# A scan written out in full, with its stores issued by POOL instead of SyncE

## The chip, the cores and the metric
The kernel runs on one core of one Trainium2 chip. The metric is device time in microseconds (us); lower is better. The engines are TensorE (PE), VectorE (DVE), ScalarE (ACT), GpSimd (POOL) and SyncE (SP), each with its own stream of instructions; they meet through semaphores. A core has 16 DMA engines.

## The reference
One "metaformer" layer on `x` of 16 images x 128 channels x 64 x 64 (float32). The part that the change touches is the recurrence at its end; what goes before gives `t` (the tokens) and `Wx`.

```python
x = x + conv(layer_norm_over_channels(x))      # 3x3 convolution with three weight sets, quantized
t = x.reshape(16, 128, 4096).transpose(0, 2, 1)
Wx = layer_norm(t) @ W.T                       # then batch statistics: scale and shift per channel
Wx = (Wx - mean) * rsqrt(var + 1e-5) * gamma + beta
def step(yt, wx_t):
    yt = sigmoid(wx_t + yt @ V.T)
    return (yt, yt)
_, ys = scan(step, zeros, Wx over the 4096 tokens)
out = t + ys
```

## The kernel before
**First stage.** 32 units of two slabs each go through normalization, convolution, quantization and the product with W. It ends at about 1516 us of the span and is the same in both kernels. It leaves `t` and `Wx` in two scratch tensors in device memory, and has prefetched the first windows of the scan.

**The scan.** The 4096 tokens of an image are cut into K = 32 chunks that run side by side, each started by 12 warm-up steps, so that 128 steps remain. A step works on 16 images x 32 chunks = 512 columns, in four groups of 128. For each group TensorE multiplies by V (L3510, two matmul records), VectorE adds the scaled Wx from SBUF to the PSUM result (L3442), and ScalarE applies bias and sigmoid (L3409) and writes y. The groups hide each other's latencies.

**Windows and rounds.** Eight steps are a window (WIN = 8), four windows a round (RING = 4), and there are ROUNDS = 4 rounds: 16 windows, here named (r,u). A window of t, of Wx or of the output is 2048 KB. SBUF has four slots for wx and four for t, slot u for window (r,u); y has two. POOL adds y to t in place, in two halves of four steps (L3387), and raises `added`; the t slot is then stored to `out`, and only when that store has landed can t of the next round be loaded into the slot. ScalarE may not start a window before the window two earlier has been added. The last two Wx windows of the sweep are kept in SBUF from the first stage, so wx(3,2) and wx(3,3) are not loaded. Of the last window, VectorE adds the last two steps (L3472), and SyncE stores it in two halves (L3319).

**The queue.** SyncE issues every DMA, in an order written out by hand. In `round_and_loads` it does, for each u: wait until VectorE has used wx(r,u) (`z_used`, L3305), load wx(r+1,u) (L3295); wait for `added`, store window (r,u) (L3312); wait for the landing of store (r,u-1), load t(r+1,u-1) (L3299). After the fourth window it waits for that store too and loads t(r+1,3).

**Loops.** VectorE runs rounds 0 to 2 as a loop (L3459) and round 3 as straight code; POOL likewise; TensorE runs round 0 straight and 1 to 3 as a loop; ScalarE loops over all four; SyncE loops over rounds 0 and 1.

**After the sweep** the ends of the chunks are compared with those of the warm-up; were the difference too large, further sweeps would run (`if_again`, with a loop register as `v`). The first sweep has `v` = 0.

Of the kernel before, what the change touches and what calls it, by code (L numbers as in the profile page):

```python
# [18 lines left out]
RING = 4  # L19
# [3176 lines left out]
class Scan:  # L3196


    def __init__(self, nc, stack, out, windows, affine, banks, ident, wx_buf):
# [6 lines left out]
        ROUNDS = STEPS // (WIN * RING)  # L3206
# [3 lines left out]
        kept, t_w, wx_w, y_w = windows.chip["kept"], windows.chip["t"], windows.chip["wx"], windows.y  # L3210
# [10 lines left out]
        def sem(name):  # L3221
            return stack.enter_context(nc.semaphore(name))
# [9 lines left out]
        last_y = y_w[:, 1, :, WIN - 1, :]  # L3232
        zp = [[banks[2 * g + n] for n in range(2)] for g in range(GROUPS)]

        stored = [sem(f"stored{n}") for n in range(RING)]
        stored_last = sem("stored_last")
        vt, scale, shift = affine.vt, affine.scale, affine.shift
        vy_ready = [sem(f"vy_ready{g}") for g in range(GROUPS)]
# [2 lines left out]
        added, start_ready = sem("added"), sem("start_ready")  # L3241
# [4 lines left out]
        ADDED_CREDIT = 2  # L3246

        def steps_before(v, r, u):
            return (v * ROUNDS + r) * (RING * WIN) + WARM_STEPS + u * WIN

        def windows_before(v, r, u):
            return (v * ROUNDS + r) * RING + u
# [9 lines left out]
            return bank[:, 0:GI * K].rearrange("p (b k) -> p b k", k=K)  # L3262

        def rounds(eng, v, do_round):
            with eng.Fori(0, ROUNDS) as r:
                do_round(v, r)

        def if_again(eng, sweep, after=None):

            eng.wait_ge(again_ready, 1)  # L3270
            with eng.If(eng.value_load(again[0:1, 0:1], min_val=0, max_val=1) > 0):
                with eng.Fori(1, K) as v:
                    sweep(v)
                if after is not None:
                    after()
# [12 lines left out]
        def sync(sp):  # L3288
            def window(view, s, u):
                if isinstance(s, int):  # L3290
                    return view[s, u].rearrange("c b n -> c (b n)")
                return view[bass.ds(s, 1), u].rearrange("a c b n -> (a c) (b n)")

            def load_wx(s, u):
                sp.dma_start(wx_w[u][:, :, :, :].rearrange("c b j k -> c (b j k)"), window(windows.dram["wx"], s, u))\  # L3295
                    .then_inc(wx_in[u], 16)

            def load_t(s, u):
                sp.dma_start(t_w[u].rearrange("c b j k -> c (b j k)"), window(windows.dram["t"], s, u))\  # L3299
                    .then_inc(t_in[u], 16)  # L3300

            def z_used(v, r, u):

                for g in range(GROUPS):
                    sp.wait_ge(z_ready[g], steps_before(v, r, u) + WIN)  # L3305

            def store(v, r, u):

                sp.wait_ge(added, windows_before(v, r, u) + 1 + ADDED_CREDIT)
                w = r * RING + u  # L3310
                dst = out[w] if isinstance(r, int) else out[bass.ds(w, 1)].rearrange("a c n -> (a c) n")
                sp.dma_start(dst, t_w[u].rearrange("c b j k -> c (b j k)")).then_inc(stored[u], 16)  # L3312

            def store_last(v):

                for half in range(2):
                    sp.wait_ge(added_late, v * GROUPS + 2 * half + 2)
                    imgs = slice(half * IMAGES // 2, (half + 1) * IMAGES // 2)
                    sp.dma_start(out[ROUNDS * RING - 1].rearrange("c (b n) -> c b n", b=IMAGES)[:, imgs],  # L3319
                                 t_w[RING - 1].rearrange("c b j k -> c b (j k)")[:, imgs])\  # L3320
                        .then_inc(stored_last if half else stored[RING - 1], 16)

            def round_and_loads(v, r, wx_slots):

                for u in range(RING):
                    if u < wx_slots:
                        z_used(v, r, u)
                        load_wx(r + 1, u)
                    store(v, r, u)
                    if u:  # L3330
                        sp.wait_ge(stored[u - 1], (v * ROUNDS + r + 1) * 16)
                        load_t(r + 1, u - 1)
                sp.wait_ge(stored[RING - 1], (v * ROUNDS + r + 1) * 16)
                load_t(r + 1, RING - 1)

            def sweep(v):
                with sp.Fori(0, ROUNDS - 2) as r:
                    round_and_loads(v, r, RING)
                round_and_loads(v, ROUNDS - 2, KEPT_FROM)
                for u in range(RING - 1):  # L3340
                    store(v, ROUNDS - 1, u)
                store_last(v)

            for u in range(RING):
                if not wx_extra[u]:
                    load_wx(0, u)
                if not t_extra[u]:
                    load_t(0, u)
            sweep(0)

            def all_stored(sweeps):
                for u in range(RING):
                    sp.wait_ge(stored[u], sweeps * ROUNDS * 16)
                sp.wait_ge(stored_last, sweeps * 16)

            all_stored(1)

            def again_sweep(v):

                for u in range(RING):  # L3360
                    sp.wait_ge(stored[u], v * (ROUNDS * 16))
                for u in range(RING):
                    load_wx(0, u)
                    if u == RING - 1:
                        sp.wait_ge(stored_last, v * 16)
                    load_t(0, u)
                sweep(v)

            def again_sweeps():
                all_stored(K)  # L3370

            if_again(sp, again_sweep, again_sweeps)

        def gpsimd(pool):
            pool.sem_inc(added, ADDED_CREDIT)

            def do_round(v, r):
# [12 lines left out]
            def sweep(v):  # L3390
                with pool.Fori(0, ROUNDS - 1) as r:
                    do_round(v, r)
# [38 lines left out]
        def vector(dve):  # L3431
# [20 lines left out]
            def do_window(v, r, u):  # L3452

                loads = v * (ROUNDS if u < KEPT_FROM else ROUNDS - 1) + r + 1
                dve.wait_ge(wx_in[u], loads * 16 + wx_extra[u])
                window(wx_w[u], steps_before(v, r, u))

            def wx_rounds(v):
                with dve.Fori(0, ROUNDS - 1) as r:  # L3459
                    for u in range(RING):  # L3460
                        do_window(v, r, u)
# [28 lines left out]
        def tensor(pe):  # L3490
# [24 lines left out]

            def do_round(v, r):
                for u in range(RING):
                    window(u % 2, steps_before(v, r, u), 0, isinstance(r, int) and u == 0)

            def sweep(v):  # L3520
                do_round(v, 0)
                with pe.Fori(1, ROUNDS) as r:
                    do_round(v, r)

            sweep(0)

# [53 lines left out]
```

## Time and profile before
| | us |
|---|---|
| median of 3 runs | 1756.69 (1756.57 to 1757.05) |
| the profiled execution | 1755.01 |
| its span (first to last instruction) | 1753.2 |
| TensorE matmul busy | 1612.4 (92%) |
| VectorE busy | 1416.5 (81%) |
| POOL busy | 1320.5 (75%) |
| ScalarE busy | 1256.1 (72%) |
| mean DMA rate over the span | 137 GB/s |

Busy shares are means over both stages, and the scan is only the last 237 us of the span. To read it, one goes from the slices to the stretches of the scan, and then to the chain of waits, which follows the work that ended last back in time. "issue" in it is time in which an engine waited for nothing that the profile shows. A wait for several semaphores is put down to the one that came last by the profile.

### The profile page before, as it was taken

What the parts mean: (1) busy time and instruction counts of PE and PEld (TensorE: products, weight loads), DVE (VectorE), ACT (ScalarE), POOL (GpSimd) and SP (SyncE); (2) the same over time, 40 slices, a digit from 0 to 9 for tenths busy, and PEclk for the clock granted to TensorE, in tenths of its full rate; (3) what the DMA queues carried; (4) which work ended last, traced back from release to release, by engine and by line L of the source; (5) the groups of instructions that cost most, each with busy time, mean ns of one, the idle gap of its engine ahead of it and who ended that gap; (6) DMA issues with size and microseconds to landing.
All of it is one profiled execution on the core that took longest, in us unless ns stands there. A gap on an engine that the chain in (4) does not pass through costs nothing.

```text
span 1753.2 us, 31772 instructions
## 1 busy us (share of the span) xinstructions
PE 1612.4 (92%) x8880; PEld 952.9 (54%) x8880; DVE 1416.5 (81%) x4029; ACT 1256.1 (72%) x2826; POOL 1320.5 (75%) x914
## 2 busy tenths in 40 slices
PE   1389999999999999999999999999999999798895
PEld 0134555555555555555555555554555555687774
DVE  8789987888788878887888788888787666797785
ACT  5476887777777777777777777777776555697785
POOL 5659988888888888888888888877788612076656
PEclk9999999999999999999999999999999999898997
DMA  4012343232323222222223222232222136879998
GB/s 156 1 62 83 97 131 99 97 97 88 103 95 102 87 98 97 98 96 97 97 97 98 97 97 97 97 108 85 97 73 85 61 105 244 341 288 407 414 391 333
DMA packets 95566, 240.78 MB, mean 137 GB/s; under 512 B 5776, under 2 KB 72464, under 8 KB 88848
## 3 DMA queue, kind: packets, MB, share of 16 engines
q1 hardware_dynamic: 95376, 238.57, 37.8%
q8 instruction: 79, 1.29, 0.3%
q14 instruction: 111, 0.91, 0.2%
HBM read 137.63 MB, written 100.66 MB: 136 GB/s over the span
## 4 chain that ended last, share of the span: by engine, by line
PE 83%; issue 6%; DVE 5%; ACT 3%; POOL 2%; DMA 0%; DVEq 0%; ACTq 0%; SPq 0%; POOLq 0%
PE bank L2618 60%; PE bank L3510 9%; PE bank L2599 6%; PE bank L2587 3%; PE bank L2606 3%; PE bank L2568 1%; ACT arena L764 1%; DVE st_x L1569 1%; POOL arena L3387 1%; DVE arena L1679 0%; DVE nm_x L1588 0%; ACT side L3409 0%; POOL arena L504 0%; DVE st_t L1704 0%; POOL arena L575 0%
## 5 line engine op out<-in xcount | busy, mean ns | idle before, releaser
L2618 PE MATMUL bank<-arena,side 128*128 128x512 f16 x2592 | 601.5, 385 | 38.4 <-DVE side L1558 28.5
L2618 PE MATMUL bank<-side 128*128 128x512 f16 x2592 | 598.1, 383 | 4.3 <-ACT arena L831 3.1
L2618 PEld LDWEIGHTS bank<-arena,side 128*128 128x128 f16 x2592 | 252.4, 98 | 324.6 <-issue 37.6
L2618 PEld LDWEIGHTS bank<-side 128*128 128x128 f16 x2592 | 252.2, 98 | 284.5 <-ACT arena L831 3.6
L581 POOL TENSOR_TENSOR arena<-arena 128x1024 f32<-128x1024 f32 x62 | 148.7, 2406 | 124.8 <-ACT arena L854 124.7
L867 ACT ACTIVATE arena<-bank,rs_t 128x128 f32<-128x128 f32 x512 | 146.0, 373 | 108.6 <-issue 51.3
L3510 PE MATMUL bank<-side,vt 128*128 128x128 f32 x1112 | 195.8, 327 | 26.1 <-ACT side L3409 23.6
L764 ACT ACTIVATE arena<-arena,nm_x,rk_x 128x128 int16<-128x128 f32 x512 | 203.7, 492 | 10.1 <-DVE nm_x L1588 6.4
L3409 ACT ACTIVATE side<-z,shift 128x128 f32<-128x128 f32 x560 | 187.7, 395 | 31.9 <-DVE z L3442 19.3
L3510 PEld LDWEIGHTS bank<-side,vt 128*128 128x128 f32 x1112 | 171.1, 200 | 50.8 <-ACT side L3409 33.6
L3387 POOL TENSOR_TENSOR arena<-arena,side 128x2048 f32<-128x2048 f32 (+1 forms) x32 | 142.5, 4464 | 62.1 <-ACT side L3409 47.2
L537 POOL TENSOR_TENSOR arena<-arena 128x896 f32<-128x896 f32 (+1 forms) x58 | 179.8, 3099 | 4.3 <-DVE arena L1604 4.3
L575 POOL TENSOR_TENSOR side<-arena,side 128x448 f16<-128x448 f32 (+1 forms) x96 | 122.7, 1303 | 61.0 <-ACT side L805 60.9
L1704 DVE BATCH_NORM_STATS2 st_t<-bank 128x6 f32<-128x128 f32 x512 | 113.6, 284 | 65.6 <-PE bank L2587 64.8
L575 POOL TENSOR_TENSOR arena<-arena 128x448 f16<-128x448 f32 (+1 forms) x96 | 123.9, 1314 | 40.4 <-ACT arena L805 40.1
L3442 DVE SCALAR_TENSOR_TENSOR z<-arena,scale,bank 128x128 f32<-128x128 f32 x368 | 116.4, 347 | 38.0 <-issue 16.3
L2599 PEld LDWEIGHTS bank<-wct,arena 128*128 128x128 f32 x1024 | 134.3, 194 | 21.1 <-issue 3.0
L2599 PE MATMUL bank<-wct,arena 128*128 128x128 f32 x1024 | 136.6, 277 | 2.4 <-ACT arena L867 2.4
L876 ACT ACTIVATE arena<-bank 128x512 f32<-128x512 f32 x128 | 77.1, 602 | 62.2 <-PE bank L2606 59.6
L1679 DVE TENSOR_SCALAR arena<-arena 128x2048 int16<-128x2048 int16 x96 | 104.8, 1094 | 20.0 <-ACT arena L837 10.5
L844 ACT ACTIVATE arena<-arena,cs_col 128x1024 int16<-128x1024 f32 x96 | 110.8, 1154 | 2.1 <-DVE arena L1664 2.0
L1569 DVE BATCH_NORM_STATS2 st_x<-arena 128x6 f32<-128x128 f32 x512 | 104.6, 276 | 3.2 <-DMA arena<-in_x_tok 3.2
(132 smaller groups left out, 2704.3 us busy)
## 6 DMA issues: line engine op xcount, KB each, us to landing
arena<-in_x_tok SPq DMA_DIRECT2D x64, 512.0 KB, 3.5
arena<-in_x SPq DMA_DIRECT2D x64, 512.0 KB, 4.7
t_scratch<-arena SPq DMA_DIRECT2D x64, 512.0 KB, 3.3
wx_scratch<-arena SPq DMA_DIRECT2D x64, 512.0 KB, 2.9
arena<-t_scratch SPq DMA_DIRECT2D x15, 2048.0 KB, 14.6
out<-arena SPq DMA_DIRECT2D x15, 2048.0 KB, 19.4
arena<-wx_scratch SPq DMA_DIRECT2D x6, 2048.0 KB, 15.4
side<-wx_scratch SPq DMA_DIRECT2D x4, 2048.0 KB, 20.9
```

The lines of the kernel that those rows point to most:

```text
L537: nc.gpsimd.tensor_tensor(D[:, 0:n * 4 * K], wide[:, first + 2 * K:first + 2 * K + n * 4 * K], wide[:, first:first + n * 4 * K], ALU.subtr ...
L575: nc.gpsimd.tensor_tensor(L[u.image][there], F[here], H[u.image][there], ALU.subtract)\
L581: nc.gpsimd.tensor_tensor(t_buf[:, h, :], t_buf[:, h, :], x_buf[:, h, :], ALU.add)\
L764: last = nc.scalar.activation(q[:, tile_cols(k)], x_tok_of(u, h)[:, tile_cols(k)], ACT.Identity, bias=nm_x[:, h, k:k + 1], scale=rk_x[:, h ...
L867: last = nc.scalar.activation(wn[:, t, k, :], w_bank(u, t)[:, tile_cols(k)], ACT.Copy, scale=rs_t[:, 2 * h + t, k:k + 1])
L1569: last = nc.vector.bn_stats(st_x[:, h, k, :], x_tok_of(u, h)[:, tile_cols(k)])
L2599: last = nc.tensor.matmul(w_bank(u, t)[:, tile_cols(k)], t_cols(h, t, k), wct[:, :], start=True, stop=True)
L2618: ins = nc.tensor.matmul(by_k(bank[u.pair(k)][:, :]), weights[:, c, g, tap, :], data, start=first and n == 0, stop=n == 3 * TAPS - 1, skip ...
L3387: last = nc.gpsimd.tensor_tensor(tt, tt, yy, ALU.add)
L3409: nc.scalar.activation(y_w[:, slot, g * GI:(g + 1) * GI, jj, :], z[:, g, jj % 2, :, :], ACT.Sigmoid, bias=shift[:, 0:1]).then_inc(y_ready[ ...
L3442: nc.vector.scalar_tensor_tensor(out=z[:, g, jj % 2, :, :], in0=wx[:, g * GI:(g + 1) * GI, jj, :], scalar=scale[:, 0:1], in1=cols(zp[g][jj ...
L3510: nc.tensor.matmul(cols(zp[g][jj % 2]), vt[:, :], prev_y(slot, jj, g), start=True, stop=True)\
```

## The change
It does two things, both for the first sweep alone.

- Every engine's loop over the rounds of sweep 0 is written out, so that no engine jumps back in it. Further sweeps keep their loops. The branch `isinstance(v, int)` tells the two apart.
- POOL issues the stores of the first fifteen windows itself, on its own DMA queue. Behind the second half of its add it waits for its own `added`, then issues the store, which raises a new semaphore `stored_first[u]`. SyncE keeps all the loads and the two halves of the last window, and waits for `stored_first[u - 1]` before it loads t into a slot. At the end SyncE waits for the new semaphores and raises `stored[u]` four times by what the loop of further sweeps expects.

```diff
         def rounds(eng, v, do_round):
-            with eng.Fori(0, ROUNDS) as r:
-                do_round(v, r)
+            if isinstance(v, int):
+                for r in range(ROUNDS):
+                    do_round(v, r)
+            else:
+                with eng.Fori(0, ROUNDS) as r:
+                    do_round(v, r)
...
+            def t_stored(v, r, u):
+                if isinstance(v, int):
+                    sp.wait_ge(stored_first[u], (r + 1) * 16)
+                else:
+                    sp.wait_ge(stored[u], (v * ROUNDS + r + 1) * 16)
...
                     if u < wx_slots:
                         z_used(v, r, u)
                         load_wx(r + 1, u)
-                    store(v, r, u)
+                    if not isinstance(v, int):
+                        store(v, r, u)
                     if u:
-                        sp.wait_ge(stored[u - 1], (v * ROUNDS + r + 1) * 16)
+                        t_stored(v, r, u - 1)
                         load_t(r + 1, u - 1)
-                sp.wait_ge(stored[RING - 1], (v * ROUNDS + r + 1) * 16)
+                t_stored(v, r, RING - 1)
                 load_t(r + 1, RING - 1)
...
-            all_stored(1)
+            for u in range(RING):
+                sp.wait_ge(stored_first[u], (ROUNDS - 1 if u == RING - 1 else ROUNDS) * 16)
+            sp.wait_ge(stored_half, 16)
+            sp.wait_ge(stored_last, 16)
+
+            for u in range(RING):
+                sp.sem_inc(stored[u], ROUNDS * 16)
...
                     last.then_inc(added, 1)
+                    if isinstance(v, int) and not last_window:
+
+                        pool.wait_ge(added, windows_before(v, r, u) + 1 + ADDED_CREDIT)
+                        pool.dma_start(out[r * RING + u], t_w[u].rearrange("c b j k -> c (b j k)"))\
+                            .then_inc(stored_first[u], 16)
```

The loops of `sweep` on SyncE, POOL and TensorE and of `wx_rounds` on VectorE are written out in the same way as `rounds` above.

## Rows read from the trace of the kernel before
**Rows 1.** The page's slices of the span: matmul and DMA busy tenths.
```profile
PE   1389999999999999999999999999999999798895
...
DMA  4012343232323222222223222232222136879998
```
**Rows 2.** The chain that ended last: start, duration, what.
```profile
1533.42 0.22 PE bank L3506 x2
...
1577.72 0.06 DVEq L3459
1577.78 6.32 issue
```
**Rows 3.** VectorE's timeline: start, duration, operation, count, idle time before it.
```profile
1584.42 1.12 DVE L3442 SCALAR_TENSOR_TENSOR z<-arena,scale,bank 128x128 f32<-128x128 f32 x4 [6.43 <-issue]
...
1589.15 1.12 DVE L3442 SCALAR_TENSOR_TENSOR z<-arena,scale,bank 128x128 f32<-128x128 f32 x4 [1.86 <-issue]
...
1637.25 1.12 DVE L3442 SCALAR_TENSOR_TENSOR z<-arena,scale,bank 128x128 f32<-128x128 f32 x4 [5.85 <-issue]
...
1642.25 1.12 DVE L3442 SCALAR_TENSOR_TENSOR z<-arena,scale,bank 128x128 f32<-128x128 f32 x4 [2.13 <-issue]
```
**Rows 4.** Stretches; last come granted clock, DMA share and GB/s.
```profile
1546.00:1662.00 116.00, 100.79 (x576) 88.12 (x575) 90.89 (x288) 96.44 (x288) 81.44 (x18) 0.91 1.00 409
1662.00:1670.00 8.00, 8.00 (x49) 6.96 (x48) 7.28 (x24) 7.60 (x25) 4.54 (x1) 1.00 0.52 183
1670.00:1718.00 48.00, 41.08 (x237) 35.79 (x236) 36.43 (x119) 38.51 (x119) 30.86 (x7) 0.93 1.01 421
1718.00:1722.00 4.00, 4.00 (x25) 3.45 (x25) 3.74 (x13) 3.94 (x13) 4.00 (x2) 1.00 0.69 221
```
**Rows 5.** POOL's timeline in the scan, same columns as rows 3.
```profile
1534.41 0.61 POOL L3398 COPY ends<-side 128x512 f32<-128x512 f32 x1 [59.41 <-ACT side L3409]
1540.39 4.54 POOL L3387 TENSOR_TENSOR arena<-arena,side 128x2048 f32<-128x2048 f32 x1 [5.36 <-ACT side L3409]
1545.83 4.55 POOL L3387 TENSOR_TENSOR arena<-arena,side 128x2048 f32<-128x2048 f32 x1 [0.91 <-ACT side L3409]
...
1651.38 4.53 POOL L3387 TENSOR_TENSOR arena<-arena,side 128x2048 f32<-128x2048 f32 x1 [0.91 <-ACT side L3409]
...
1703.59 8.97 POOL L3387 TENSOR_TENSOR arena<-arena,side 128x2048 f32<-128x2048 f32 x2 [13.33 <-DMA arena<-t_scratch]
...
1723.85 15.80 POOL L3387 TENSOR_TENSOR arena<-arena,side 128x2048 f32<-128x2048 f32 x4 [0.68 <-ACT side L3409]
```
**Rows 6.** The lines of the stores, L3312 and L3319: issues and landings.
```profile
DMA to landing us min/median/max: 7.5/19.4/30.4
...
L3319 SPq DMA_DIRECT2D out<-arena x2: 332/332/333, 1740.5 to 1741.1; - x2
...
DMA to landing us min/median/max: 7.7/9.0/10.3
```
**Rows 7.** SyncE's timeline: issues of single DMAs (first wx load, late stores and t).
```profile
1545.47 0.35 SPq L3295 DMA_DIRECT2D arena<-wx_scratch  x1
...
1668.15 0.42 SPq L3312 DMA_DIRECT2D out<-arena  x1
...
1688.95 0.33 SPq L3299 DMA_DIRECT2D arena<-t_scratch  x1
1689.32 0.67 SPq L3312 DMA_DIRECT2D out<-arena  x1
```
**Rows 8.** TensorE's timeline, the longest stretch without a gap.
```profile
1643.08 63.41 PE L3510 MATMUL bank<-side,vt 128*128 128x128 f32 x370 [1.59 <-ACT side L3409]
```
**Rows 9.** SyncE's waits in the scan: us in total, times, longest.
```profile
SPq L3299 <- DMA out<-arena: 111.1, 10, 19.2
...
SPq L3312 <- POOL arena L3387: 36.9, 9, 9.3
```
**Rows 10.** The line of the wx loads, L3295: from issue to landing.
```profile
DMA to landing us min/median/max: 7.6/17.2/26.3
```

More of the change, by code:

```diff
@@ L3233, in __init__ @@
         zp = [[banks[2 * g + n] for n in range(2)] for g in range(GROUPS)]
+        stored_first = [sem(f"stored_first{n}") for n in range(RING)]
         stored = [sem(f"stored{n}") for n in range(RING)]
+        stored_half = sem("stored_half")
         stored_last = sem("stored_last")
@@ L3320, in store_last @@
                                  t_w[RING - 1].rearrange("c b j k -> c b (j k)")[:, imgs])\
-                        .then_inc(stored_last if half else stored[RING - 1], 16)
+                        .then_inc(stored_last if half else stored[RING - 1] if not isinstance(v, int) else stored_half, 16)
+            def t_stored(v, r, u):
[3 more added lines that the diff above has]
+                    sp.wait_ge(stored[u], (v * ROUNDS + r + 1) * 16)
             def round_and_loads(v, r, wx_slots):
@@ L3328, in round_and_loads @@
                         load_wx(r + 1, u)
-                    store(v, r, u)
+                    if not isinstance(v, int):
+                        store(v, r, u)
                     if u:
-                        sp.wait_ge(stored[u - 1], (v * ROUNDS + r + 1) * 16)
+                        t_stored(v, r, u - 1)
                         load_t(r + 1, u - 1)
-                sp.wait_ge(stored[RING - 1], (v * ROUNDS + r + 1) * 16)
+                t_stored(v, r, RING - 1)
                 load_t(r + 1, RING - 1)
             def sweep(v):
-                with sp.Fori(0, ROUNDS - 2) as r:
-                    round_and_loads(v, r, RING)
+                if isinstance(v, int):
+                    for r in range(ROUNDS - 2):
+                        round_and_loads(v, r, RING)
+                else:
+                    with sp.Fori(0, ROUNDS - 2) as r:
+                        round_and_loads(v, r, RING)
                 round_and_loads(v, ROUNDS - 2, KEPT_FROM)
-                for u in range(RING - 1):
-                    store(v, ROUNDS - 1, u)
+                if not isinstance(v, int):
+                    for u in range(RING - 1):
+                        store(v, ROUNDS - 1, u)
                 store_last(v)
@@ L3388, in do_round @@
                     last.then_inc(added, 1)
+                    if isinstance(v, int) and not last_window:
+                        pool.wait_ge(added, windows_before(v, r, u) + 1 + ADDED_CREDIT)
+                        pool.dma_start(out[r * RING + u], t_w[u].rearrange("c b j k -> c (b j k)"))\
+                            .then_inc(stored_first[u], 16)
             def sweep(v):
-                with pool.Fori(0, ROUNDS - 1) as r:
-                    do_round(v, r)
+                if isinstance(v, int):
+                    for r in range(ROUNDS - 1):
+                        do_round(v, r)
+                else:
+                    with pool.Fori(0, ROUNDS - 1) as r:
+                        do_round(v, r)
                 do_round(v, ROUNDS - 1)
@@ L3458, in wx_rounds @@
             def wx_rounds(v):
-                with dve.Fori(0, ROUNDS - 1) as r:
-                    for u in range(RING):
-                        do_window(v, r, u)
+                if isinstance(v, int):
+                    for r in range(ROUNDS - 1):
+                        for u in range(RING):
+                            do_window(v, r, u)
+                else:
+                    with dve.Fori(0, ROUNDS - 1) as r:
+                        for u in range(RING):
+                            do_window(v, r, u)
                 for u in range(KEPT_FROM):
@@ L3517, in do_round @@
                 for u in range(RING):
-                    window(u % 2, steps_before(v, r, u), 0, isinstance(r, int) and u == 0)
+                    window(u % 2, steps_before(v, r, u), 0, isinstance(r, int) and r == 0 and u == 0)
             def sweep(v):
                 do_round(v, 0)
-                with pe.Fori(1, ROUNDS) as r:
-                    do_round(v, r)
+                if isinstance(v, int):
+                    for r in range(1, ROUNDS):
+                        do_round(v, r)
+                else:
+                    with pe.Fori(1, ROUNDS) as r:
+                        do_round(v, r)
             sweep(0)
```

## The prediction

> **What bounds the kernel now.** I read the slices of the span first: 40 slices in which the matmul engine is at 9 tenths nearly throughout, while the DMA row climbs from 2 or 3 tenths to 9 only at the end [rows 1]. The reader is to see two stages there: a first one that the change does not touch, and the scan, in which the DMA engines are as full as TensorE. Second come the chain of waits and VectorE's timeline. In the scan the chain is one TensorE line, broken at 1577.78 by 6.32 us of "issue" behind VectorE's loop instruction L3459 [rows 2], and a second time one round later; VectorE's own idle time there is 6.43, 1.86, 5.85 and 2.13 us [rows 3]. Nothing else released these: VectorE jumped back to the start of its loop and had no instruction to run. That is 16.3 us, and it is what the change seems made for. Third, the stretches with the DMA share: from 1546 to 1662 us the share is 1.00, through both of these stalls, then 0.52 for 8 us, then 1.01 [rows 4]. So the scan is bound by transfers. Last I read how it ends: GpSimd (POOL) waits 13.3 us for a load of t, then adds almost without a pause until 1739.6 [rows 5], VectorE adds the rest, the last store is issued at 1741.1 and lands 10.3 us later, at 1751.4 [rows 6], 1.8 us ahead of the end of the span. The path that sets the end is: transfers ahead of t(3,0), the load of round 3's first window; its landing at 1703.6; POOL's 36.0 us; the last store.
>
> **The count of transfers.** From 1545.5 on [rows 7] SyncE moves ten wx windows, twelve t windows and sixteen output windows, 38 pieces of 2048 KB (the last in two halves). t(3,0) is issued at 1688.95, and ahead of it on the one queue stand ten stores and 18 loads [rows 7]: with itself 29 pieces. The DMA engines were idle for 3.8 us of that time (48% of 8 us at 1662 to 1670 [rows 4]). So a piece costs (1703.6 - 1545.5 - 3.8) / 29 = 5.3 us. The whole run gives the same: 1.2 us more of idleness at 1718 to 1722 [rows 4], (1751.4 - 1545.5 - 3.8 - 1.2) / 38 = 5.3 us. This pace, with its landings, I use below. The bare pace of the full stretch, 409 GB/s [rows 4], would be 5.13 us.
>
> **The change, part by part.**
> *Loops written out.* VectorE's two jumps back inside the first sweep disappear, with 16.3 us of stall [rows 3]. The same is done on TensorE, ScalarE, POOL and SyncE, whose own jumps lie in the same gaps: VectorE's is the one that ended last. Straight code must still be fetched; that costs between nothing (TensorE ran 370 matmuls in 63.41 us without a gap [rows 8]) and one 6.43 us stall; I take nothing, as VectorE inside its loop shows no such gap after the second one. What is late next: the transfers, which were busy all through both stalls. A faster engine only asks for its loads sooner, from a queue that is full. I cost the 16.3 us at zero. The Trainium skill (Runtime: NRT & Kernel Launch, Instruction fetch mechanics) says that a taken branch to code outside the fetched window stalls the engine and that full unrolling avoids it; the stall in these rows agrees, and if the engines set the end the sum by it would be 16.3 us shorter.
>
> *SyncE loses fifteen stores and the waits for POOL before them.* Before, store(2,0) was ready when POOL had ended its second half at 1655.9 [rows 5] but went out at 1668.15 [rows 7], as SyncE stood in a wait for another store (up to 19.2 us [rows 9]). The 3.8 us of DMA idleness there go: worth 3.8 us, if nothing else moves. Loads no longer stand behind the wait for POOL (36.9 us in all [rows 9]); they are issued up to about 8 us sooner, again into a full queue: zero.
>
> *POOL issues fifteen stores.* Each is a wait for its own add, then the DMA. Queued behind on POOL is only the first half of the next window's add; ScalarE, which waits for `added`, is released before it. No row shows a DMA issued by POOL. SyncE's takes 0.33 us [rows 7] and POOL's shortest compute, a copy, 0.61 us [rows 5]. From the other side, POOL has 0.9 us idle before each half and takes 4.53 us for it [rows 5], so 1.9 us per window would make POOL a limit; 2.0 is my upper end, 0.33 my lower. I take 1.0, between the copy and POOL's slack per half. While TensorE leads, all of it is hidden; in the tail, where POOL runs back to back, three of them are on the path: 3.0 us (1.0 to 6.0). The Trainium skill (DMA: Bandwidth & Descriptors, SWDGE vs HWDGE vs iDMA) would leave plain copies to SP or ACT, since POOL builds its descriptors in software; its figure for the first byte is 0.4 us more than on SP's path, which would put an estimated 1.2 us on three stores.
>
> *Two queues in place of one.* This decides. On one queue the pieces go in the order of issue: t(3,0) overtook two of round 2's stores, (2,2) and (2,3), the first of which was issued right after it [rows 7]. On a queue of its own a store does not stand behind the loads. That a second queue is served beside a full first one, the trace shows: VectorE's instructions came in 6.4 us [rows 3] while pieces on SyncE's queue took a median of 19.4 us to land [rows 6]. If the two are served in turn, a store beside loads takes about 2 x 5.3 = 10.6 us, and POOL hands over one per 10.9 us (two halves of 5.45 us [rows 5]). So stores keep up with POOL and all the waiting falls on the loads. wx(3,0) is the 17th load: with 10.5 stores it lands at 1545.5 + 27.5 x 5.3 = 1691, while unstalled steps would want it at 1533.4 [rows 2] + 12 x 10.9 = 1664: VectorE waits some 27 us for loads where it waited 16 for instructions. t(2,3) is the 16th: 1545.5 + 26 x 5.3 = 1683, POOL ends that window 9.1 us later at 1692 and its store, 1 + 10.6 us on, lands before 1705. So all twelve stores stand ahead of t(3,0), not ten: 31 pieces, 1545.5 + 31 x 5.3 = 1709.8, in place of 1703.6. With the 3.8 us of idleness already out of the pace, the net is +6.2 us; bounds are 29 pieces (1699.2) and, if landings lag further, 32 (1715.1).
> The Trainium skill (DMA: Bandwidth & Descriptors, Queues, rings and completion order) says that a DMA engine takes its queues in turn, a packet at a time; the row on VectorE's instructions fits, and no run yet shows it for two bulk streams. Its section Issuing engines are not separate DMA queues says that a second issuer saves issue time alone, which speaks against a gain here.
>
> *The tail.* From t(3,0) POOL needs 1703.6 to 1739.6 = 36.0 us, of which 3 x 9.05 + 6.8 = 33.95 are adds [rows 5] and 2.1 waits. After: 33.95 + 3.0, and no waits (the other loads come 5.3 to 10.6 us apart, POOL's period is 10.1): 1709.8 + 36.95 = 1746.7. Then, before, 11.8 us to the last landing (1751.4), with three stores ahead of it. After, those have landed: the second half is issued 1.4 us on, less the first half's head start of 0.6, and 2048 KB on an empty queue land in 7.6 us [rows 10]: 8.4 us. Saved: 3.4 us. SyncE's five waits and four semaphore increments at the end: nothing seen, under 0.3 us.
>
> **Sum against the profiled execution.** 1709.8 + 36.95 + 8.4 + 1.8 = 1756.9 us of span, against 1753.2: +3.7 (6.2 later load, 3.0 POOL's issues, -2.1 POOL's waits, -3.4 tail). That execution took 1755.01 us in all; the median of the runs, 1756.69, is 3.5 above its span. Forecast: 1756.69 + 3.7 = 1760.4.
>
> **The rivals.**
> *R1, faster: stores gain no place.* If the second queue gets so small a share that t(3,0) again has 29 pieces ahead, it lands at 1699.2, and the end is then set by the sum of all pieces: 1545.5 + 38 x 5.3 = 1746.9, with the 1.8 us 1748.7 of span, -4.5: 1752.2. For it: DMA idleness goes, and the end before had 5.0 us of it. Against: instructions did get past the queue.
> *R2, about the same: one store gains.* 30 pieces: 1704.5, the rest as in the forecast: 1751.6 of span, 1755.1. For it: compute that is later than I reckon leaves store (2,3) behind t(3,0).
> *R3, faster: two queues fill what one leaves.* Pace 5.13 rather than 5.3: 1545.5 + 38 x 5.13 = 1740.4, 1742.2 of span, 1745.7. Against: the share was 1.00 already.
> *R4, faster: the engines are the bound.* The stalls come off whole: 1756.7 - 16.3 = 1740.4. Against it stands the pieces' total, even at 5.13 us. The rule on instruction fetch named above is this case.
> *R5, slower still: POOL's issue.* At 2.0 us each POOL needs 9.1 + 2.0 = 11.1 per window against 10.9; it decides from 1.9 us on. In the tail +3 us more, and with the 32nd piece +5.3: 1765.2 of span, 1768.7.
> *R6: the code does not do what it says* (straight code stalls as the jumps did): as the transfers hide such stalls, the time is the forecast's; it has no chance of its own.
>
> **Chances.** One measurement of this kernel can tell about 0.2% (3.5 us) from no change. Forecast 0.40, of which 0.28 beyond that line and 0.12 within, since its 3.7 us lie at it; R5 0.14; R2 0.16; R1 0.20; R3 0.08; R4 0.02. Slower 0.28 + 0.14 = 0.42, same 0.12 + 0.16 = 0.28, faster 0.30. Cases of both signs hold most of the chance; the forecast's own range is 1757 to 1765. The range for all is 1745 to 1769: R4 and what lies beyond R3 and R5 are left out.
>
> **What would show it.** In the profile after: no "issue" gap of over 1 us in VectorE's chain (loops). VectorE waiting for wx loads, in sum 20 us or more, with a store's landing at a median near 12 us and a wx load's above 25 us (stores pass loads). POOL's issues at 0.5 to 1.5 us each. t(3,0) landed at 1706 to 1713; POOL's last add after 1743. A DMA share of 1.0 from 1546 on without the dip at 1662. I am wrong if stores land as late as before (R1), if a load lands by 1700, or if the GB/s of full stretches rise above 421.

## The result, and the profile after
The changed kernel is a little faster: 1753.99 us median of 20 runs (1752.05 to 1757.43), against 1756.83 us for the kernel before in as many runs. That is 2.8 us less by the medians. The ratio is 0.9986, 95% interval 0.998 to 0.9993, or 2.5 us less. The forecast was 3.7 us more.

| | before | after |
|---|---|---|
| median, us | 1756.83 | 1753.99 |
| profiled execution, us | 1755.01 | 1754.60 |
| its span, us | 1753.2 | 1752.7 |
| landing of t(3,0), us from the span's start | 1703.6 | 1706.2 |
| end of POOL's last add | 1739.6 | 1742.8 |
| last landing | 1751.4 | 1750.7 |

The two profiled executions lie only 0.5 us apart in span, since the one of before was 1.8 us under its median and the one of after 0.6 over. A reader who compares traces here must keep that in mind: they show where time moved, and the medians how much it was in sum.

The slices of the page after, against [rows 1]: the DMA row is the same in the last nine slices but for the very last, which falls from 8 tenths to 6.

```profile
PE   1389999999999999999999999999999999799785
...
DMA  4022343232223232323333222232222136879996
...
q1 hardware_dynamic: 93216, 207.12, 33.7%
q0 software_dynamic: 2160, 31.46, 4.3%
```

POOL's fifteen stores are the new queue q0. The stretches of the kernel after (last come granted clock, DMA share, GB/s), against [rows 4]; the last line is that of the kernel before for the last stretch:

```profile
1546.00:1662.00 116.00, 106.28 (x615) 92.45 (x614) 94.86 (x307) 100.42 (x307) 88.19 (x28) 0.96 1.00 415
1662.00:1670.00 8.00, 8.00 (x49) 6.92 (x48) 7.51 (x25) 7.90 (x25) 3.68 (x2) 1.00 1.00 426
1670.00:1718.00 48.00, 33.30 (x189) 29.25 (x189) 29.55 (x94) 31.43 (x95) 30.57 (x10) 0.88 1.00 423
...
1722.00:1746.00 24.00, 15.70 (x93) 13.26 (x92) 17.80 (x53) 16.04 (x48) 20.12 (x7) 0.89 0.50 210
```

```profile
1722.00:1746.00 24.00, 13.21 (x76) 10.92 (x76) 15.40 (x47) 13.28 (x40) 16.97 (x5) 0.82 0.99 403
```

The dip at 1662 to 1670 us, 0.52 before, is gone. From 1722 to 1746 us the DMA engines are half idle (0.50), where the share was 0.99 before: the last load of t was issued at 1706.8 and took 15.5 us, and the stores of round 3 come one at a time, as POOL gets to them. One engine is left that sets the pace. It is POOL, in its timeline after, against [rows 5]:

```profile
1584.99 4.53 POOL L3413 TENSOR_TENSOR arena<-arena,side 128x2048 f32<-128x2048 f32 x1 [0.18 <-ACT side L3444]
...
1595.27 0.57 POOL L3418 DMA_DIRECT2D out<-arena  x1 [0.30 <-POOL arena L3413]
...
1691.79 0.57 POOL L3418 DMA_DIRECT2D out<-arena  x1 [0.30 <-POOL arena L3413]
1706.24 8.97 POOL L3413 TENSOR_TENSOR arena<-arena,side 128x2048 f32<-128x2048 f32 x2 [13.88 <-ACT side L3444]
1715.51 0.57 POOL L3418 DMA_DIRECT2D out<-arena  x1 [0.30 <-POOL arena L3413]
...
1735.95 6.81 POOL L3413 TENSOR_TENSOR arena<-arena,side 128x2048 f32<-128x2048 f32 x2
```

The 13.88 us before 1706.24 are put down to ScalarE, which had long been done: the load of t(3,0) is what came. It was issued at 1670.45 and took 35.7 us. From 1706.24 on POOL has no gap but its own issues: 0.30 us waiting for its add and 0.57 us issuing, 0.9 with the start of the next add. The landings by line, first the stores on POOL's queue (L3418), then the wx loads (L3303), against [rows 6] and [rows 10]:

```profile
L3418 POOL DMA_DIRECT2D out<-arena x15: 571/573/793, 1551.4 to 1735.4; - x15
...
DMA to landing us min/median/max: 6.6/14.9/15.6
...
DMA to landing us min/median/max: 8.1/31.9/46.7
```

Stores land in 14.9 us instead of 19.4, wx loads in 31.9 instead of 17.2. And VectorE's timeline, against [rows 3], has no gap put down to "issue" any more; a wait for a load stands in its place:

```profile
1591.74 9.40 DVE L3477 SCALAR_TENSOR_TENSOR z<-arena,scale,bank 128x128 f32<-128x128 f32 x28 [0.55 <-PE bank L3550]
...
1626.96 1.12 DVE L3477 SCALAR_TENSOR_TENSOR z<-arena,scale,bank 128x128 f32<-128x128 f32 x4 [3.77 <-DMA arena<-wx_scratch]
```

### The profile page after: what moved, and what is told of

It is laid out like the page before. It is cut to its first block, busy times and chain, and to the rows that moved or that the text cites. A ratio compares the mean times of both kernels' runs of the same rounds, so it can differ in the third digit from the quotient of the medians.

```text
span 1752.7 us, 31328 instructions
## 1 busy us (share of the span) xinstructions
PE 1611.5 (92%) x8880; PEld 952.4 (54%) x8880; DVE 1416.5 (81%) x4029; ACT 1255.3 (72%) x2826; POOL 1329.0 (76%) x929
## 4 chain that ended last, share of the span: by engine, by line
PE 80%; issue 5%; DVE 5%; DMA 4%; ACT 3%; POOL 2%; DVEq 0%; SPq 0%; ACTq 0%; POOLq 0%
PE bank L2618 60%; PE bank L2599 6%; PE bank L3550 6%; PE bank L2587 3%; PE bank L2606 3%; DMA arena<-wx_scratch 2%; PE bank L2568 1%; POOL arena L3413 1%; DMA out<-arena 1%; ACT arena L764 1%; DVE st_x L1569 1%; ACT side L3444 1%; DVE arena L1679 0%; DVE nm_x L1588 0%; POOL arena L504 0%
## 5 line engine op out<-in xcount | busy, mean ns | idle before, releaser
L1679 DVE TENSOR_SCALAR arena<-arena 128x2048 int16<-128x2048 int16 x96 | 105.6, 1102 | 20.0 <-ACT arena L837 10.5
## 6 DMA issues: line engine op xcount, KB each, us to landing
out<-arena POOLq DMA_DIRECT2D x15, 2048.0 KB, 14.9
arena<-wx_scratch SPq DMA_DIRECT2D x6, 2048.0 KB, 31.9
```

## The experiments
The table gives, for nine of the kernels, the ratio to the kernel before, measured beside it on the same chip. The kernel before had medians of 1756.8 to 1758.5 us on these occasions, so a difference between two rows is better taken from the ratios (0.001 is 1.8 us) than from the medians. Times to the right are read from each trace, in us.

| kernel | median, us | ratio (95%) | t(3,0) lands | POOL's last add ends | span |
|---|---|---|---|---|---|
| before | 1756.83 | 1 | 1703.6 | 1739.6 | 1753.2 |
| after | 1753.99 | 0.9986 (0.998 to 0.9993) | 1706.2 | 1742.8 | 1752.7 |
| loops written out alone | 1750.94 | 0.9964 (0.995 to 0.9977) | 1698.6 | 1734.9 | 1747.7 |
| POOL's stores alone | 1760.05 | 1.0018 (1.0009 to 1.0027) | 1710.7 | 1747.2 | 1757.5 |
| VectorE's loop alone | 1751.71 | 0.997 (0.9959 to 0.998) | 1701.8 | 1738.1 | 1750.6 |
| after, last stores on SyncE | 1751.13 | 0.9964 (0.9951 to 0.9978) | 1704.8 | 1738.5 | 1748.5 |
| the same, VectorE adds four steps | 1749.17 | 0.9953 (0.9939 to 0.9966) | 1705.2 | 1736.7 | 1747.4 |
| after, wx loads by ScalarE | 1746.89 | 0.9938 (0.9924 to 0.9951) | 1699.1 | 1736.3 | 1746.3 |
| loops out, store moved ahead | 1745.30 | 0.9933 (0.992 to 0.9947) | 1696.6 | 1733.6 | 1743.8 |

### The two halves of the change, each alone
Written-out loops alone, from the changed kernel:

```diff
-                    if not isinstance(v, int):
-                        store(v, r, u)
+                    store(v, r, u)
...
-                    if isinstance(v, int) and not last_window:
-                        pool.wait_ge(added, windows_before(v, r, u) + 1 + ADDED_CREDIT)
-                        pool.dma_start(out[r * RING + u], t_w[u].rearrange("c b j k -> c (b j k)"))\
-                            .then_inc(stored_first[u], 16)
```

> The loops of the first sweep written out on every engine; SyncE still issues all stores, in the order of before. Theory T (transfers bind the scan, the jumps' stalls lie beside them): within 0.2% of before; the two stalls of VectorE are gone, and waits for t and wx take their place. Rival E (the engines' stalls are on the path, and POOL's stores gave the gain back): faster than before by 10 to 16 us, and faster than the changed kernel. Rival Q (the second queue alone made the 2.8 us): the same as before, with the load of t for round 3 landing at 1703 us or later.

It ran in 1750.94 us, ratio 0.9964: 6.3 us under before, which none of the three theories gave (3.5 us at most, 10 to 16 us, or nothing). Its stretches:

```profile
1546.00:1662.00 116.00, 110.47 (x646) 95.65 (x646) 99.23 (x323) 104.59 (x324) 86.10 (x19) 0.99 1.00 412
1662.00:1670.00 8.00, 8.00 (x44) 7.38 (x43) 6.95 (x22) 7.31 (x21) 2.68 (x1) 0.73 0.97 383
```

The DMA dip at 1662 goes with the loops alone, without a second queue. And SyncE's order gets on sooner (its timeline): the first store of round 2 goes out at 1663.28, not 1668.15, and t(3,0) is asked for at 1683.03, not 1688.95 [rows 7].

```profile
1663.28 0.43 SPq L3320 DMA_DIRECT2D out<-arena  x1
...
1683.03 0.33 SPq L3307 DMA_DIRECT2D arena<-t_scratch  x1
```

So the queue was not always full before. My reading of the order of events is that VectorE's stalls held back the adds, the adds the stores, and the stores the next requests, until the DMA engines ran short of transfers; the runs show the two ends of this chain, the stalls and the dip, go together.

POOL's stores alone, with the loops as before:

```diff
-                if isinstance(v, int):
-                    for r in range(ROUNDS - 1):
-                        do_round(v, r)
-                else:
-                    with pool.Fori(0, ROUNDS - 1) as r:
-                        do_round(v, r)
+                with pool.Fori(0, ROUNDS - 1) as r:
+                    do_round(v, r)
...
+                        w = r * RING + u
+                        dst = out[w] if isinstance(r, int) else out[bass.ds(w, 1)].rearrange("a c n -> (a c) n")
+                        pool.dma_start(dst, t_w[u].rearrange("c b j k -> c (b j k)"))\
```

> The loops kept as before; POOL issues the first fifteen stores on its own queue. Theory T: within 2 us of the changed kernel, since stalls of 16 us in VectorE still hide beside the transfers; TensorE stands at the jumps in place of waiting for wx. Rival E: slower than the changed kernel by 8 us or more. Rival Q: the same as the changed kernel, 2 to 4 us faster than before.

1760.05 us, ratio 1.0018: this half is a loss of 3 us by itself, and t(3,0) lands at 1710.7, 7.1 us later than before. All three theories missed this too: it is 6.1 us above the changed kernel, where T allowed 2 and E began at 8, and it is slower than before, where Q had it faster. The halves add up: 0.9964 x 1.0018 = 0.9982, against 0.9986 measured for both, within the intervals. The loops' half gains some 6 us, POOL's half gives 3 to 4 of it back.

### What the jumps cost when transfers do not bind
Both kernels store only 2 of 16 images in each of the first fifteen windows, so their output is incomplete; SyncE issues the stores.

```diff
-                sp.dma_start(dst, t_w[u].rearrange("c b j k -> c (b j k)")).then_inc(stored[u], 16)
+                few = 2 * WIN * K
+                sp.dma_start(dst[:, 0:few], t_w[u].rearrange("c b j k -> c (b j k)")[:, 0:few]).then_inc(stored[u], 16)
```

> The kernel before with each store of the first fifteen windows cut to 2 of 16 images (256 KB), so that the transfers cannot bind; the rest of the output is not written. Theory T: the scan then runs at the engines' pace with the jumps' stalls still in it; about 20 to 30 us faster than before, TensorE idle for some 15 us or less at the jumps (an instruction fetch waits less when the queue is short). Rival E gives the same here; the pair with the next kernel tells.

> The same cut of the stores to 2 of 16 images, with the loops written out and the stores still on SyncE. Theory T: once transfers do not bind, the written-out loops are worth what the jumps cost there, 5 to 16 us against the kernel with loops and cut stores. If the jumps cost nothing even then, the gap between the two is under 2 us and the stalls were caused by the full DMA queues.

1742.56 us (0.9914) with loops, 1725.37 us (0.9818) without: the jumps are worth 17.2 us once next to nothing hides them (the DMA share from 1546 to 1662 us was 0.85 and 0.93), just above the 5 to 16 us that were expected. The kernel with loops was 14.6 us faster than before (1757.18 us beside it), less than the 20 to 30 that I had put down. VectorE's timeline in it:

```profile
1585.94 1.12 DVE L3443 SCALAR_TENSOR_TENSOR z<-arena,scale,bank 128x128 f32<-128x128 f32 x4 [5.54 <-issue]
1590.88 1.12 DVE L3443 SCALAR_TENSOR_TENSOR z<-arena,scale,bank 128x128 f32<-128x128 f32 x4 [2.07 <-issue]
...
1638.94 1.12 DVE L3443 SCALAR_TENSOR_TENSOR z<-arena,scale,bank 128x128 f32<-128x128 f32 x4 [5.80 <-issue]
1643.92 1.12 DVE L3443 SCALAR_TENSOR_TENSOR z<-arena,scale,bank 128x128 f32<-128x128 f32 x4 [2.10 <-issue]
```

15.5 us in sum, against 16.3 [rows 3]: the gap hardly depends on how much is being stored. TensorE's timeline in the same kernel has more:

```profile
1537.56 43.83 PE L3511 MATMUL bank<-side,vt 128*128 128x128 f32 x256
1586.78 3.41 PE L3511 MATMUL bank<-side,vt 128*128 128x128 f32 x14 [5.40 <-ACT side L3410]
1591.71 41.04 PE L3511 MATMUL bank<-side,vt 128*128 128x128 f32 x234 [1.53 <-ACT side L3410]
```

Between the two gaps of a jump, 14 matmuls took 3.41 us, where at the pace of the row above 14 take 2.4. The granted clock from 1586.8 to 1590.2 us was 0.50, the lower of the two levels (1.2 GHz), and 1.00 before the stall. That is 1.0 us more at each of the two jumps, an estimate from these rows; with the 15.5 us it comes to 17.5, near the 17.2.

### Whose jump it is
VectorE's loop alone is written out, in the kernel before:

```diff
-                with dve.Fori(0, ROUNDS - 1) as r:
-                    for u in range(RING):
-                        do_window(v, r, u)
+                if isinstance(v, int):
+                    for r in range(ROUNDS - 1):
+                        for u in range(RING):
+                            do_window(v, r, u)
```

> The kernel before with VectorE's loop alone written out; the other four engines keep theirs. If VectorE's jump is the only late one, the time is that of all loops written out, some 6 us under before. If the other engines' jumps end just as late, TensorE, ScalarE or POOL shows the same gap at 1577 and the time stays within 1.5 us of before. I expect in between: ScalarE and TensorE jump at the same moment and fetch as much.

1751.71 us, ratio 0.997: 5.3 us under before, most of the 6, with one loop of five. Where VectorE used to stand, at the end of round 0, TensorE runs on. It does not jump back there, as its round 0 is straight code; its first jump back is at the end of round 1, between the first two rows below, with a gap of less than 0.2 us. ScalarE, which loops over all four rounds, jumps back just before each of its two rows, at 1581 and 1625 us:

```profile
1575.67 48.47 PE L3515 MATMUL bank<-side,vt 128*128 128x128 f32 x282
1624.30 1.22 PE L3515 MATMUL bank<-side,vt 128*128 128x128 f32 x8
```

```profile
1581.25 43.72 ACT L3409 ACTIVATE side<-z,shift 128x128 f32<-128x128 f32 x128 [0.20 <-DVE z L3442]
1625.26 21.80 ACT L3409 ACTIVATE side<-z,shift 128x128 f32<-128x128 f32 x64 [0.28 <-DVE z L3442]
```

The loops of TensorE, ScalarE, POOL and SyncE cost nothing that this shows; my expectation that they would hold back part of the gain was wrong, and the 1 us between this kernel and the one with all loops written out lies within the intervals. The DMA share from 1662 to 1670 us is 0.93 here, so the dip goes with VectorE's loop. The trace hides part of the gain: its scan began 2.6 us later than before (first wx load at 1548.07, not 1545.47 [rows 7]).

### POOL's chain at the end
In the changed kernel, the last three stores go back to SyncE:

```diff
-                    if isinstance(v, int) and not last_window:
+                    if isinstance(v, int) and r < ROUNDS - 1:
...
-                if not isinstance(v, int):
-                    for u in range(RING - 1):
-                        store(v, ROUNDS - 1, u)
+                for u in range(RING - 1):
+                    store(v, ROUNDS - 1, u)
```

> The changed kernel, with the stores of windows (3,0) to (3,2) given back to SyncE, which has nothing to do by then. Theory C (with two queues the end is a chain on POOL alone, from the landing of t(3,0) on): three issues of 0.9 us come off that chain, 2 to 3 us faster than the changed kernel. Rival F (the DMA engines set the end in the changed kernel too): no difference within 1 us.

1751.13 us, ratio 0.9964, 2.9 us under the changed kernel by the medians and 3.9 by the ratios. The intervals of the two ratios do not overlap, if barely (0.998 and 0.9978 are their near ends). POOL now needs 33.74 us for what took 36.5:

```profile
1704.78 33.74 POOL L3416 TENSOR_TENSOR arena<-arena,side 128x2048 f32<-128x2048 f32 x8 [13.87 <-ACT side L3447]
```

That is 2.8 us off the chain from t(3,0) to POOL's last add, and the theory that this chain sets the end holds. (In these two traces t(3,0) also landed 1.4 us apart.) The next step adds VectorE's larger part of the last window:

```diff
-        LATE = slice(WIN - 2, WIN)
+        LATE = slice(WIN // 2, WIN)
...
-                dve.wait_ge(added, windows_before(v, ROUNDS, 0) + ADDED_CREDIT)
+                dve.wait_ge(t_in[RING - 1], (v * ROUNDS + ROUNDS) * 16 + t_extra[RING - 1])
```

> The same, and VectorE adds four steps of the last window in place of two, without waiting for POOL's half; POOL adds only the first half. Theory C: POOL loses another 2.3 us and VectorE's add lies beside it: 5 to 6 us faster than the changed kernel, about 1748 us. Rival F: no gain.

1749.17 us, 2.0 us less again and 4.8 less than the changed kernel, just short of the 5 to 6 expected. POOL ends at 1736.7, 1.8 us sooner, but the last store was issued at 1739.3, only 0.7 us sooner: VectorE had its own part of the scan to do until 1736.8, so its four adds did not lie beside POOL's but came after. The intervals overlap with the run before it, so this step is no more than likely. The same edit on the kernel with all stores on SyncE:

> Loops written out, all stores on SyncE as in the first run, and VectorE's larger share of the last window. There the one queue still has three stores to move when POOL ends. Theory C with one queue: the transfers set the end, so within 1.5 us of the run without it (1750.9 us). Rival: POOL's chain sets the end there too, 3 us faster than that.

1749.59 us, ratio 0.9952 against 0.9964: 1.4 us less than without it by the medians, within what the transfers' theory allowed, 2.1 by the ratios, and inside the intervals: the time alone does not tell the two theories apart. POOL ended there at 1731.3, 3.6 us sooner, and the span is 1.8 us shorter: the last store was issued 2.7 us sooner (1733.7, not 1736.4) and then took 10.5 us to land, not 9.6.

### A third queue for the wx loads
In the changed kernel, ScalarE issues each wx load behind its own window; SyncE keeps the t loads.

```diff
-                    if u < wx_slots:
+                    if u < wx_slots and not isinstance(v, int):
...
                     window(u % 2, steps_before(v, r, u))
+                    if isinstance(v, int) and (r < ROUNDS - 2 or r == ROUNDS - 2 and u < KEPT_FROM):
+                        act.dma_start(wx_w[u][:, :, :, :].rearrange("c b j k -> c (b j k)"),
+                                      windows.dram["wx"][r + 1, u].rearrange("c b n -> c (b n)"))\
+                            .then_inc(wx_in[u], 16)
```

> The changed kernel, with the wx loads of the first sweep issued by ScalarE on a third queue. Theory S (queues are served in turn, and what lands late is what shares a queue with much): the t loads no longer stand behind wx loads, t(3,0) lands 8 us or more before 1706, and the time falls to 1744 to 1750 us, where the sum of all transfers holds it. Rival: the order of the transfers is set by their sum whatever the queue, t(3,0) lands within 2 us of 1706 and the time stays at 1754.

1746.89 us, ratio 0.9938, within the 1744 to 1750 us of theory S. t(3,0) is asked for at 1683.07, 12.6 us later than in the changed kernel, and yet lands 7.1 us sooner, at 1699.1: it takes 16.0 us and not 35.7. Landing 7.1 us sooner is a little less than the 8 us expected. What made it late in the changed kernel was what stood ahead of it on SyncE's queue. The line of the t loads from 1681 to 1691 us, and then that of the stores on POOL's queue (L3418) over the whole scan:

```profile
L3307 SPq DMA_DIRECT2D arena<-t_scratch x1: 328/328/328, 1683.1 to 1683.1; - x1
...
DMA to landing us min/median/max: 16.0/16.0/16.0
```

```profile
L3418 POOL DMA_DIRECT2D out<-arena x15: 573/573/793, 1552.7 to 1728.9; - x15
...
DMA to landing us min/median/max: 8.0/21.9/30.4
```

The stores pay: 21.9 us in the median, where they were 14.9, and so the request for t(3,0) comes later. POOL's last add ends 6.5 us sooner than in the changed kernel. With all three edits together:

> All three changes on the changed kernel: wx loads on ScalarE's queue, the last three stores back on SyncE, and VectorE's four steps of the last window. Theory: with t(3,0) at 1689 the t loads arrive one by one until 1729, so POOL loses only what it does after the last of them; 2 to 4 us faster than with the wx loads moved alone (1746.9), about 1744 us. Rival: the sum of the transfers already sets that end, no difference within 1 us.

1747.18 us, ratio 0.9945 (0.9932 to 0.9959): no gain over the 1746.89, so the rival stands. (The 1689 us in the expectation was a misreading: POOL began to add window (2,3) then, and t(3,0) landed at 1699.1.) POOL's last add ended at 1732.4, 3.9 us sooner than with the wx loads moved alone, but the last store then took 10.8 us to land and not 6.6: the transfers took back what POOL had gained.

### The order on one queue
Back to one queue, loops written out, and one store moved: window (r+1,0) is stored ahead of SyncE's wait for the store (r,3).

```diff
+                if early:
+                    store(v, r + 1, 0)
                 t_stored(v, r, RING - 1)
                 load_t(r + 1, RING - 1)
```

> Loops written out, all stores on SyncE, and the first store of a round moved ahead of SyncE's wait for the last store of the round before (with it t of round 3 can be asked for sooner). Theory F1 (with one queue the sum of the transfers sets the end once the loops are gone; the DMA engines are busy to within 6 us of the end there): t(3,0) lands 5 us or more before 1698.7, the time stays within 2 us of 1750.9. Rival C1 (POOL's chain from t(3,0) on sets it): 4 us faster or more.

1745.30 us, ratio 0.9933 (0.992 to 0.9947), 5.6 us under the same kernel without the move (5.4 by the ratios) and, with the last run below, the fastest of all. The time is what C1 asked for, 4 us or more, but by another way than either theory named: t(3,0) lands only 2.0 us sooner, at 1696.6, not 5. SyncE's timeline shows what moved, a store at 1646.44 in place of 1663.28:

```profile
1646.44 0.43 SPq L3320 DMA_DIRECT2D out<-arena  x1
...
1671.39 0.33 SPq L3307 DMA_DIRECT2D arena<-t_scratch  x1
```

t(3,0) is asked for at 1671.39 and not 1683.03. In the tail, too, the queue is shorter: the last store lands 7.0 us after its issue, where it took 9.6 without the move. The stretch from 1670 to 1718 us ran at 428 GB/s against 412. The two traces lie 3.9 us apart in span: 2.0 us at the landing of t(3,0), 2.6 us behind POOL's last add, less 0.7 us that POOL needed more between them. Where the rest of the 5.6 us of the medians lies, they do not show. The last run puts VectorE's larger add on this kernel:

> The fastest kernel so far (loops written out, all stores on SyncE, the first store of a round ahead of the wait for the last of the round before) with VectorE adding four steps of the last window. There the queue holds little when POOL ends: the last store lands 7.0 us after its issue, against 10.3 before. Theory C1 (POOL's chain from t(3,0) on sets the end): 2 to 3 us faster, about 1742.5 us. Rival F1 (the transfers set it): within 1 us of 1745.3.

1745.29 us: nothing, as F1 said. POOL ends 2.1 us sooner, at 1731.5, but the last store is issued only 1.2 us sooner (1733.9, not 1735.1) and takes 7.8 us to land, not 7.0. The source line of VectorE's four adds in this kernel (duration in ns, min/median/max), and POOL beside it:

```profile
L3501 DVE TENSOR_TENSOR arena<-arena,side x4: 677/679/4833, 1727.2 to 1733.1; 128x512 f32<-128x512 f32 x4
```

```profile
1726.97 4.49 POOL L3407 TENSOR_TENSOR arena<-arena,side 128x2048 f32<-128x2048 f32 x1 [0.69 <-DMA arena<-t_scratch]
```

One of VectorE's adds took 4.83 us, from 1727.2 to 1732.0, while POOL's ran until 1731.46; the other three took 0.68 us each. The overlap on which the edit rested did not take place. The same edit on the kernel without the moved store shows it again: VectorE's first add began at 1729.0 and took 2.87 us, and POOL's ended at 1731.3. Where VectorE began only after POOL had ended (the changed kernel with both edits, from 1736.8 on), all four took 0.68 us.

## Why the prediction was wrong
Its account of the two queues held in kind. The value that it gave to the loops, its pace of the transfers and its waits of VectorE were wrong.

**Loops written out, costed at zero: wrong.** This is the step that failed. I reckoned that "a faster engine only asks for its loads sooner, from a queue that is full". The run with that half alone gained 6.3 us, and with POOL's stores in both kernels, writing the loops out still gained 5.6 us (1.0018 against 0.9986). The sum without it was near the mark: the kernel with POOL's stores and the loops kept had a span of 1757.5 us, where the sum says 1756.9. I read the DMA share of 1.00 as a full queue, but the rate in that stretch was 409 GB/s against 428 in the best stretch of a later run, and the dip of 3.8 us, which I gave to SyncE's wait for stores, went away with the loops alone. In part it was right: of 16.3 us of stall, 10 were hidden by transfers, and with the stores cut the jumps cost 17.2 us. The Trainium skill (Runtime: NRT & Kernel Launch, Instruction fetch mechanics) gives taken branches as a cause of such stalls; these runs agree for VectorE, 6.43 and 1.86 us at its first jump, and show under 0.2 us for TensorE and 0.20 and 0.28 us for ScalarE.

**Whose jumps: right that VectorE's decides, wrong on the others.** I took the other engines' jumps to lie in the same gaps, only ending sooner. They cost nothing that shows, and TensorE's lies elsewhere. VectorE's loop alone gives a ratio of 0.997, all five 0.9964.

**POOL's issue, 1.0 us: right.** It measured 0.30 + 0.57 us and a start, 0.9 in all; three of them taken off the tail gave 2.8 us in the trace. The rule to leave plain copies to SP or ACT (the Trainium skill, DMA: Bandwidth & Descriptors, SWDGE vs HWDGE vs iDMA) held here, in the last round.

**Two queues in place of one: right in kind.** Stores passed the loads: they landed in 14.9 us, against some 12 reckoned, and wx loads in 31.9 us, where I said above 25. The count of 31 pieces, t(3,0) with them, fits but for 0.6 us: the store (2,3) landed that much after t(3,0), at 1706.8, when SyncE issued t(3,3). Alone, this half moved t(3,0) from 1703.6 to 1710.7, close to the 1709.8 of the sum, though in part by luck (next paragraph). With the wx loads on ScalarE's queue t(3,0) took 16.0 us and not 35.7. This agrees with the rule of the Trainium skill (DMA: Bandwidth & Descriptors, Queues, rings and completion order) that a DMA engine takes its queues in turn. The statement of the Trainium skill (the same page, Issuing engines are not separate DMA queues) that a second issuer saves issue time alone is not borne out here: the order changed, and with it the time, by 3 us to the worse when the stores went to a second queue, and by 7 to the better when the wx loads went to a third.

**The pace of 5.3 us: mis-sized.** (1706.2 - 1546.0) / 31 = 5.17 us. In the same way the kernel with loops and two queues gives (1710.7 - 1546.3) / 31 = 5.30, and the one with loops out and one queue (1698.6 - 1545.6) / 29 = 5.28. 31 x 0.13 us, less the later start of 0.5 us, make the 3.6 us by which t(3,0) came ahead of the 1709.8. The pace is a mean over the windows that I counted, and two things are mixed in it. One is the rate: from the first wx load to the landing of t(3,0) the DMA engines moved 398 GB/s before (with the dip) and 419 in the changed kernel. The other is what they moved beside the count: 62.9 MB before, which is 30.0 windows where I counted 29, and 67.1 MB after, 32.0 for 31, since part of what was issued behind t(3,0) moves with it. The kernel with loops and two queues ran at 419 GB/s too, and had moved 68.8 MB, 32.8 windows, when t(3,0) landed. So the 1710.7 there met the sum by two errors that cancel. My own sign of being wrong, a full stretch above 421 GB/s, came true (426 and 423); that was rival R3's mechanism, at a part of its size. The moved store on a single queue reached 428, so a second queue is not needed for it.

**VectorE waits some 27 us for loads: wrong.** It waited 13.8 us for wx loads in all, the longest 8.5 us for wx(3,0), which was there by 1686 where I had 1691.

**The tail: right.** 36.5 us on POOL (36.95 in the sum), then 9.9 us to the end of the span (10.2). POOL's last add ended at 1742.8, a shade ahead of the 1743 that I had named.

**The sum.** In the traces: -3.6 at t(3,0), -0.4 on POOL, -0.3 in the tail, so 1752.7 in place of 1756.9. The rest of the miss is the base: the execution that the sum was made against lay 1.8 us under its kernel's median, so that 0.5 us in the traces are 2.5 to 2.8 in the medians. Rival R2 came nearest in time (1755.1, against 1753.99) with another reason, one piece fewer ahead of t(3,0). Its condition, store (2,3) behind t(3,0), was met by 0.6 us, far less than the 5.2 us of a piece. R1 (1752.2) was 1.8 us off, and its sign, stores landing as late as before, did not come.

## What to carry to other kernels
A DMA share of 1.00 is not proof that an engine's stall is free: compare the GB/s of the stretch with that of the best one, and look for dips one or two transfers later, since a stall delays the requests that follow from it. With several queues, ask which transfer ends the path and what shares its queue: here POOL's queue sped up the stores and slowed down the load that the end waited for, and moving a single store ahead of a wait on SyncE gained 5.6 us. When a change has two halves, run each alone before you reason about their sum; these pulled in opposite directions.

## What the runs showed of the hardware
- VectorE's jump back cost about 6 us and then about 2 us more, seven instructions later (6.43 and 1.86 us), and nearly as much with fifteen stores cut to an eighth (5.54 and 2.07 us). TensorE's and ScalarE's jumps showed gaps of 0.16 to 0.28 us.
- A DMA share of 1.00 went with 409 GB/s over 116 us in the kernel before and with 423 GB/s over 48 us in the changed one.
- A store of 2048 KB issued by POOL takes it 0.57 us, 0.79 the first time, and 0.3 us of waiting for its own add.
- An add of two SBUF operands on VectorE took 4.83 us in place of 0.68 while POOL was adding, and 2.87 us in another kernel, and ended some 0.5 us after POOL's both times. The scan's own VectorE work, which reads one operand from PSUM, kept its 0.35 us in the mean beside POOL.
